# A four-layer graph network on one core: more weights in two parts, vectors by DMA, and layer 3's parts and copies in another order

### What is the reference?

```python
# layer 0: GAT, 8 heads of 768, then a second GAT over the 6144 columns
h = (x @ W1).reshape(n, 8, 768)                       # W1 768 x 6144
e = leaky_relu((h * a_src1).sum(-1)[src] + (h * a_dst1).sum(-1)[dst])
alpha = segment_softmax(e, dst)
h = elu(segment_sum(alpha * h[src], dst) + b1)        # per head
h2 = h @ W2                                           # W2 6144 x 768, one attention head on it
# layer 3: RGAT, 3 relations, 4 heads, ELU, then 3 relations, 1 head
xr = einsum('nd,rdf->rnf', x, W)                      # 3 x (768 x 768), twice
alpha = segment_softmax(leaky_relu((xr @ q)[type, dst] + (xr @ k)[type, src]), dst)
out = segment_sum(alpha * xr[type, src], dst) + b
x = layernorm(x + out)                                # ends the program
```

### What was edited?

It does five things.

- The vectors of all heads are loaded spread by DMA; the rows and the spreading by GpSimd are gone.
- In layer 0 the first W2 chunk of heads 2 to 5, and both of heads 6 and 7, go by parts; the output of the ELU for them gets parts of its own (`ehi`, `elo`). The last head's W2 goes half by half, first columns first.
- For heads 0 to 6 ScalarE adds the bias of the ELU as it reads the sums (`z_out`); VectorE did so before, and still does for head 7.
- In the loop over heads ScalarE's and VectorE's work is ordered anew around the parts.
- In layer 3 the parts of the second product's first chunk are made before the scores of the first, and ScalarE copies the transposed weights before the second half of the last product, not behind it. In layer 1 the transposes of one half of the nodes stand between the halves of a dense product, not behind it.

```diff
-        SPLIT += [(L0W1[i, a], h) for i in range(FIRST + 1, H0) for a in range(2) for h in range(2)]
+        for i in range(FIRST + 1, H0):
+            SPLIT += [(L0W1[i, a], h) for a in range(2) for h in range(2)]
+            if i - LAG >= W2FIRST:
+                SPLIT += [(L0W2[i - LAG, 0], h) for h in range(2)]
+        SPLIT += [(L0W2[H0 - 2, a], h) for a in range(2) for h in range(2)]
+        SPLIT += [(L0W2[H0 - 1, a], h) for h in range(2) for a in range(2)]
...
+                for g in (1, 2):
+                    if n == 3 * g + 2:
+                        load_arow(g)
...
+            def w2_half(g, a, h, n):
+
+                pe.wait_ge(ev("elu_lo"), elu_parts(g, a))
+                split_half(AC[:, h, 0:HALF], n, h, False, g == H0 - 1 and a == 1, ehi, elo)
...
-            w2(H0 - 2, 0, L0W2[H0 - 2, 0], False, False)
+            g = H0 - 2
+            w2_half(g, 0, 0, L0W2[g, 0])
             aggregate_T(H0 - 1)
-            w2(H0 - 2, 1, L0W2[H0 - 2, 1], False, False)
+            w2_half(g, 0, 1, L0W2[g, 0])
+            w2(g, 1, L0W2[g, 1], False, False)
             edge_transposes(0)
             edge_transposes(1)
...
-            w2_last(H0 - 1, L0W2, last_edges)
+            g = H0 - 1
+            for h in range(2):
+
+                for a in range(2):
+                    w2_half(g, a, h, L0W2[g, a])
+                if h == 0:
+                    edge_transposes(2)
+                    edge_transposes(3)
...
+            def z_out(g):
+
+                act.wait_ge(ev("summed"), g + 1)
+                act.wait_ge(ev("elu"), g)
+                for k in range(KT):
+                    c = g * KT + k
+                    ins = act.activation(tmp[:, 0, k * P:(k + 1) * P], block_of(TP, k), ACT.Identity, bias=biasT[:, c:c + 1])
+                ins.then_inc(ev("z"), 1)
+
+            def elu_hi(g, a):
+
+                act.wait_ge(ev("elu"), g + 1)
+                if g > W2FIRST:
+                    if a == 1 and g == H0 - 1 or a == 0:
+                        act.wait_ge(used, L0W2[g - 1, a] + 1)
+                act.activation(half(ehi, a), half(elbuf(g), a), ACT.Copy).then_inc(ev("elu_hi"), 1)
...
-            for g in range(3, H0):
+            for g in range(3, H0 - 1):
                 turned_out(g - 1)
-                if g < H0 - 1:
-                    hi_chunk(L0W1[g + 1, 0])
+                if g - LAG >= W2FIRST:
+                    hi_chunk(L0W2[g - LAG, 0])
+                hi(L0W1[g + 1, 0], 0)
                 h_out(g, L0W1[g, 1])
-                if g < H0 - 1:
-                    hi_chunk(L0W1[g + 1, 1])
+                hi(L0W1[g + 1, 0], 1)
+                z_out(g - 1)
+                hi(L0W1[g + 1, 1], 0)
                 elu_exp(g - 1)
                 expo(g)
...
+                hi(L0W1[g + 1, 1], 1)
+                if g - 1 >= W2FIRST:
+                    elu_hi(g - 1, 0)
...
+            def zmin(g):
+                dve.wait_ge(ev("z"), g + 1)
+                done(dve.tensor_scalar(tmp[:, 1, :], tmp[:, 0, :], 0.0, None, ALU.min), "zmin")
...
-            for g in range(3, H0):
-                if g < H0 - 1:
-                    lo_chunk(L0W1[g + 1, 0])
+            for g in range(3, H0 - 1):
+                if g - LAG >= W2FIRST:
+                    lo_chunk(L0W2[g - LAG, 0])
+                lo(L0W1[g + 1, 0], 0)
                 dots(g)
-                if g < H0 - 1:
-                    lo_chunk(L0W1[g + 1, 1])
-                elu_in(g - 1)
+                lo(L0W1[g + 1, 0], 1)
                 scores(g)
+                zmin(g - 1)
+                lo(L0W1[g + 1, 1], 0)
+                weights(g)
+                lo(L0W1[g + 1, 1], 1)
                 elu_end(g - 1)
-                weights(g)
+                if g - 1 >= W2FIRST:
+                    elu_lo(g - 1, 0)
...
+                act.wait_ge(ev("xr_half"), 1)
+                act.activation(half(G[:, r, :], 0), HP[:, 0, 0:HALF], ACT.Copy).then_inc(ev("xr_out"), 1)
             act.wait_ge(ev("turned2"), 1)
             act.activation(weight3_T(H3)[:, 0:2 * P], AC[:, 1, 0:2 * P], ACT.Copy).then_inc(ev("turned2_out"), 1)
+
+            act.wait_ge(ev("qk_out"), 5)
+            act.activation(half(G[:, REL - 1, :], 1), HP[:, 1, 0:HALF], ACT.Copy).then_inc(ev("xr_out"), 1)
...
             lo(L3W[1, 2, 0], 1)
             lo(L3W[1, 2, 1], 1)
+            for h in range(2):
+                lo(L3W[2, 0, 0], h)
             scores3(1)
...
-            for g in SPREAD:
-                pool.wait_ge(ev(f"vrow{g}"), 32)
-
-                pool.wait_ge(ev("weights"), 1)
-                for j in range(2):
-                    pool.partition_broadcast(arow(g)[j], vrow(g)[j]).then_inc(ev("vectors"), 1)
-                pool.wait_ge(ev("vectors"), 2 * g)
```

More of the change, by code:

```diff
@@ L37 @@
 FIRST = 2
+W2FIRST = 2
 LAG = 2
@@ L164, in build @@
         xlo = parts[:, 4 * CHUNK + D:4 * CHUNK + 2 * D]
+        ehi = parts[:, 4 * CHUNK + 2 * D:4 * CHUNK + 3 * D]
+        elo = parts[:, 4 * CHUNK + 3 * D:4 * CHUNK + 4 * D]
         ohk = bias[:, 0:4, :].rearrange("p a b -> p (a b)").bitcast(BF16).rearrange("p (t n) -> p t n", t=ET)
@@ L283, in arow @@
             return [G[:, 2 * (g % 3) + j, 0:width(g)] for j in range(2)]
-        SPREAD = (1, 2, 3)
         def loads_of(g):
[L289 to L294, removed]
+            return g // 3 + 1
         def hbuf(g):
@@ L329, in chunk_part, with elu_parts @@
         def chunk_part(n):
-            return 0 if n in [L1D["out_W", 0]] + [L0W1[i, 0] for i in range(H0)] + [L3W[y, r, 0] for y in (1, 2) for r in range(REL)] else 1
+            return 0 if n in [L1D["out_W", 0]] + [L0W2[i, 0] for i in range(H0)] + [L0W1[i, 0] for i in range(H0)] + [L3W[y, r, 0] for y in (1, 2) for r in range(REL)] else 1
+        def elu_parts(g, a):
+            if g < H0 - 2:
+                return g - W2FIRST + 1
+            return H0 - 2 - W2FIRST + 2 * (g - (H0 - 2)) + a + 1
         def first_halves(k):
@@ L363, in load_arow @@
             def load_arow(g):
[L364 to L367, removed]
                 if g < G0F:
@@ L384, in _ @@
             for n in range(N):
-                for g in range(4, G0F + 1):
+                for g in range(3, G0F + 1):
                     if n == L0W1[g - 3, 1] + RAW + 2:
@@ L438, in _ @@
                     sp.dma_start(bst[64 + KT:64 + 2 * KT, :], rows_of("L1_gnn_agg_b2")).then_inc(ev("ld_bst"), 16)
-                if n in (2, 3, 4):
-                    load_arow(n - 1)
+                for g in (1, 2):
+                    if n == 3 * g + 2:
+                        load_arow(g)
                 if n == 20:
@@ L461, in wait_chunk, with dense @@
                 pe.wait_ge(raw_landed[n % RAW], 16 * (n // RAW + 1))
-            def dense(outs, left, n, kts, start, stop, mid=None, halves_out=None):
+            def dense(outs, left, n, kts, start, stop, mid=None, halves_out=None, between=None):
                 k, c = shape_of(n)
@@ L485, in dense, with split_half @@
                         last.then_inc(ev(halves_out), 1)
+                    if between and i == 0:
+                        between()
                 last.then_inc(used, 1)
-            def split_half(o, n, h, start, stop, late=None):
+            def split_half(o, n, h, start, stop, left_hi=xhi, left_lo=xlo, late=None):
                 k = SPLIT.index((n, h))
@@ L500, in split_half @@
                     for j in range(m):
-                        product(xhi, hi_of(k), j, j == 0, False)
+                        product(left_hi, hi_of(k), j, j == 0, False)
                     for j in range(m):
-                        product(xhi, lo_of(k), j, False, False)
+                        product(left_hi, lo_of(k), j, False, False)
                     pe.wait_ge(ev(late[0]), late[1])
                     for j in range(m):
-                        last = product(xlo, hi_of(k), j, False, j == m - 1)
+                        last = product(left_lo, hi_of(k), j, False, j == m - 1)
                 else:
                     for j in range(m):
-                        product(xhi, hi_of(k), j, j == 0, False)
-                        product(xhi, lo_of(k), j, False, False)
-                        last = product(xlo, hi_of(k), j, False, j == m - 1)
+                        product(left_hi, hi_of(k), j, j == 0, False)
+                        product(left_hi, lo_of(k), j, False, False)
+                        last = product(left_lo, hi_of(k), j, False, j == m - 1)
                 if h == 0:
@@ L598, in w2 @@
                     pe.wait_ge(ev("cnt_out"), 1)
+                if (n, 0) in SPLIT:
+                    for h in range(2):
+                        w2_half(g, a, h, n)
+                    return
                 if a == 0:
@@ L713, in _ @@
             turn(H0 - 1)
-            w2(H0 - 2, 0, L0W2[H0 - 2, 0], False, False)
+            g = H0 - 2
+            w2_half(g, 0, 0, L0W2[g, 0])
             aggregate_T(H0 - 1)
-            w2(H0 - 2, 1, L0W2[H0 - 2, 1], False, False)
```

(115 more changed lines are left out.)

### What did one profiled run look like?

One profiled execution on the slowest core, in us unless ns is written; L12 is line 12 of the kernel. 1 busy time (PEld: TensorE's weight loads), 2 busy tenths in 40 slices (PEclk: granted clock), 3 DMA queues, 4 the chain that ended last, 5 costly groups with the idle time before them and its releaser, 6 DMA issues.

```text
span 439.4 us, 5594 instructions
## 1 busy us (share of the span) xinstructions
PE 414.5 (94%) x2082; PEld 324.6 (74%) x2082; DVE 262.1 (60%) x559; ACT 161.8 (37%) x232; POOL 16.2 (4%) x25
## 2 busy tenths in 40 slices
PE   6997999999999999999999999998999989988983
PEld 3574778877866766886699989995465679987952
DVE  3977796678343579874254451152685656468755
ACT  2133534424112324641178861101134227374411
POOL 1090000000000000000000000000000000000000
PEclk9998999999999999999999969999999999999999
DMA  8999999999986508999990004494999939400001
GB/s 289 372 400 401 399 395 392 380 388 357 358 283 229 215 1 311 375 401 369 402 344 1 1 0 145 145 312 160 280 344 341 396 119 324 179 1 1 0 0 37
DMA packets 40766, 108.15 MB, mean 246 GB/s; under 512 B 4266, under 2 KB 4887, under 8 KB 40484
## 3 DMA queue, kind: packets, MB, share of 16 engines
q1 hardware_dynamic: 40308, 107.78, 67.1%
q10 hardware_dynamic: 432, 0.02, 0.1%
HBM read 107.40 MB, written 0.39 MB: 245 GB/s over the span
## 4 chain that ended last, share of the span: by engine, by line
PE 63%; issue 20%; DVE 8%; DMA 3%; ACT 2%; SPq 2%; POOL 0%; POOLq 0%; DVEq 0%; ACTq 0%
PE AC L483 14%; PE HP L497 6%; PE HP L483 5%; PE AC L770 5%; DMA raw<-L_gnn_W_dram 3%; PE AC L619 3%; PE TP L592 3%; PE SB L896 2%; PE AC L850 2%; PE HP L880 2%; PE TP L880 2%; PE SB L483 2%; PE TP L841 2%; PE AC L759 2%; PE AC L497 1%
## 5 line engine op out<-in xcount | busy, mean ns | idle before, releaser
L1452 DVE TENSOR_TENSOR parts<-raw,parts 128x1152 fp32r<-128x1152 f32 x46 | 61.4, 1377 | 21.7 <-ACT parts L1101 21.3
L483 PE MATMUL AC<-raw,elT 128*128 128x384 f32 x216 | 74.3, 495 | 0.0
L497 PE MATMUL HP<-parts 128*128 128x384 f32 x306 | 58.2, 343 | 1.7 <-DVE parts L1452 1.4
L483 PEld LDWEIGHTS AC<-raw,elT 128*128 128x128 f32 x216 | 40.4, 194 | 25.2 <-issue 2.2
L497 PEld LDWEIGHTS HP<-parts 128*128 128x128 f32 x306 | 52.8, 188 | 4.2 <-DVE parts L1452 2.0
L1101 ACT ACTIVATE parts<-raw 128x1152 fp32r<-128x1152 f32 x46 | 51.1, 1157 | 7.1 <-PE HP L497 5.1
L483 PE MATMUL HP<-raw,xT 128*128 128x384 f32 (+1 forms) x108 | 41.8, 534 | 0.3 <-ACT xT L1090 0.3
L483 PEld LDWEIGHTS HP<-raw,xT 128*128 128x128 f32 x108 | 19.7, 190 | 16.2 <-issue 9.1
L1483 DVE CUSTOM_DVE_ANT_0 tmp<-Hs,G 128x768 f32<-128x768 f32 (+1 forms) x24 | 22.1, 923 | 13.4 <-ACT Hs L1139 12.8
L1159 ACT ACTIVATE tmp<-tmp 128x768 f32<-128x768 f32 (+1 forms) x12 | 9.3, 772 | 47.3 <-DVE tmp L1517 47.3
L1757 DVE TENSOR_TENSOR parts<-tmp,parts 128x768 fp32r<-128x768 f32 x16 | 15.3, 958 | 18.0 <-ACT parts L1292 18.0
(11 more groups left out here) (261 smaller groups left out, 647.5 us busy)
## 6 DMA issues: line engine op xcount, KB each, us to landing
raw<-L_gnn_W_dram SPq DMA_DIRECT2D x42, 1152.0 KB, 11.0
raw<-L_gnn_W_type_dram SPq DMA_DIRECT2D x12, 1152.0 KB, 6.6
raw<-L_gnn_W_dram SPq DMA_DIRECT2D x16, 768.0 KB, 6.1
raw<-L_gnn_msg_W_dram SPq DMA_DIRECT2D x6, 1152.0 KB, 16.3
raw<-L_gnn_agg_W_dram SPq DMA_DIRECT2D x4, 1152.0 KB, 11.2
G<-L_gnn_a_src_dram SPq DMA_DIRECT2D x7, 384.0 KB, 9.0
G<-L_gnn_a_dst_dram SPq DMA_DIRECT2D x7, 384.0 KB, 11.3
raw<-L_gnn_W_dram SPq DMA_DIRECT2D x6, 384.0 KB, 6.5
```

Of the source, the lines that this page charges most:

```text
L483: last = pe.matmul(o, left(kt), w[:, j, a:b], start=start and j == 0, stop=stop and j == k - 1)
L497: return pe.matmul(o, x[:, kt * P:(kt + 1) * P], w[:, j, :], start=start and first, stop=stop and final)
L1452: dve.tensor_tensor(lo_of(k), half_of(k), hi_of(k).bitcast(F32), ALU.subtract).then_inc(ev("lo_made"), 1)
```

### How long did it take before?

| | |
|---|---|
| median of 3 runs | 439.05 us (438.9 to 439.92) |
| the profiled execution | 441.67 us, span 439.4 us |
| TensorE busy | 414.5 us, 94% of the span |
| VectorE busy | 262.1 us, 60% |
| ScalarE busy | 161.8 us, 37% |
| mean granted TensorE clock | 0.987 of full speed |
| DMA rate, 20 to 50 us | 400 GB/s |
| DMA rate, 90 to 120 us | 359 to 373 GB/s |
| `hi` of a half chunk (L1101), mean | 1.157 us on ScalarE |
| `lo` of a half chunk (L1452), mean | 1.377 us on VectorE |
| dot product of a head (L1483), mean | 0.923 us, two per head |

### What was expected?

TensorE was taken to set layer 0's pace from about 52 us, a VectorE chain from 24 to 52 us. Gains of 4.4 + 4.8 + 2.7 = 11.9 us, less 2 us for DMA, gave 10 us: 429 us, between 424.5 and 434.5.

### What happened to the run time?

Faster: a run takes 1.5% less time than it did.

The changed kernel takes 430.33 us (median of 4 runs, 429.57 to 434.82), beside 438.98 us before (4 runs, 436.89 to 439.92): 8.65 us less. The ratio is 0.9845, with a 95% interval of 0.9805 to 0.9886. The profiled execution took 429.68 us, with a span of 427.9 us, beside 439.4 us in the profile before.

What follows compares the result with a forecast made beforehand.

Steps and rivals of the forecast that it cites:

- The parts of W2: Layer 0: eight W2 chunks at 3.12 us instead of 3.87 save 6.0 us, less 1.2 us for stalls: 4.8 us.
- The price per chunk: Layer 0: a W2 chunk takes 3.87 us from the raw weights and 3.12 us from its parts.
- the period: Layer 0: one head follows the other in 14.9 us, where it was 15.66 us before.
- VectorE would just fit: A head in layer 0: six subtractions of 1.36 us and some 5.5 us other work, 13.7 us of 14.9.
- the allowance for stalls at the end: End of layer 0: parts of heads 6 and 7 and the ELU come one after the other, 1.2 us taken off.
- The early chain: Layer 0, 24 to 52 us: waits of 2.4 and 0.3 us and 1.7 us of slow matmuls go, 4.4 us.
- 2 us for the DMA: DMA stretch already at 400 GB/s: 2.4 MB more, 6 us of transfers, of which 2 us reach TensorE.
- Layer 3: Layer 3: reordered copy removes most of a 1.70 us wait, earlier parts give 1.1 us; together 2.7 us.
- The other side: Four half-chunk slots with VectorE over 90% lengthen each head 1 to 2 us, late vectors delay first heads: 443 us; chance 0.07.

### Why was the prediction right, and where its terms were off?

The forecast was 429 us in a range of 424.5 to 434.5, and 430.33 was measured: direction and range held. That the total came so near is in part luck: at a like clock the change is worth about 7 us (spans of 427.8 and 427.9 us beside 434.2 to 435.2), against the 10 us of the forecast, two of whose three terms were too large, and 0.9 us came from layer 1, which the forecast left out. The main cause is less work and less waiting on TensorE: W2 chunks of layer 0 multiplied from parts, at 3.12 us in place of 3.87, and three waits taken out of layer 3. The transposes of a head's attention weights, its turn, mark where a head stands on TensorE. With all W2 of layer 0 multiplied straight again, and nothing else undone, the stretch from the turn of head 3's weights to the end of layer 0 took 78.20 us instead of 75.02 and the kernel 434.81 us in place of 430.33. With layer 3's parts made late again and its copies in the old order, the stretch from the transposes before layer 3 to the end took 81.65 us instead of 78.77 and the kernel 435.69 us. These 3.2 and 2.9 us, and 0.9 us in layer 1, are nearly the whole gain at an equal clock.

**The parts of W2, forecast 4.8 us, measured 3.2.** The price per chunk was right, 3.87 us straight and 3.12 us from parts, and so was the period: from head 3 to head 6 the turns of the weights follow each other in 14.92, 14.99 and 15.05 us where 14.9 was forecast. The forecast that VectorE would just fit held as well. In windows of one head each (busy time of PE, PEld, DVE, ACT, POOL, then granted clock, DMA share, GB/s) the changed kernel shows

```profile
66.01:80.93 14.92, 14.92 (x82) 13.29 (x81) 12.71 (x21) 10.10 (x16) 0.00 (x0) 1.00 1.03 402
80.93:95.92 14.99, 14.99 (x82) 13.24 (x81) 13.01 (x21) 10.51 (x17) 0.00 (x0) 1.00 1.02 390
95.92:110.97 15.05, 15.05 (x82) 13.23 (x81) 13.31 (x22) 10.51 (x17) 0.00 (x0) 1.00 1.03 395
```

with VectorE busy for 12.7 to 13.3 us of a head, where 13.7 was forecast, and TensorE never idle. The step that failed is the allowance for stalls at the end, 1.2 us, where 2.6 us were lost. Four of the eight chunks lie there. They should save 3.0 us, and with these four alone straight again the stretch from the turn of head 6's weights to the end of layer 0 took 30.47 instead of 30.06 us, so they saved 0.4. The rest went mostly into waits for VectorE (0.82 us for the weights, which now stand behind parts, 0.58 and 0.20 us for parts), which the kernel with these four straight doesn't have, and by the starts of its matmuls some 0.8 us into chunks multiplied in smaller pieces: where no next head has to be prepared, the last ELU and its parts are a chain that TensorE has nothing to hide behind.

**The early chain, forecast 4.4 us less 2 us for the DMA, so 2.4 us.** The 1.9 us that the two profiles show between the weights of head 0 and of head 2 are about the 1.7 us by which a low clock had lengthened twelve matmuls before (5.74 against 4.04 us in the same view); at an equal clock some 0.2 us is left. The forecast counted that 1.7 us as part of its gain, but such a low clock comes and goes between runs: behind the like wait before head 2's weights the changed kernels showed it in three of five profiles. The second step that failed is that the waits were taken off one by one: the forecast removed 2.4 us before head 1's weights and 0.3 us before head 2's, and the second grew to 2.37 us, of which 0.82 us stayed even with no vectors to load. Head 2's dot product waited 5.33 us for its vectors behind the weights in the queue. The 2 us allowed for the 2.4 MB were right: with none loaded or spread for heads 1 to 3 (they took head 0's), the stretch from head 0's weights to head 2's took 22.88 instead of 24.78 us. Loading head 2's vectors three chunks earlier didn't help, since the next W1 chunk then came 2.5 us later, at 39.82 instead of 37.36 us, and TensorE waited 2.76 us. With GpSimd spreading them again the stretch took 24.26 us. So GpSimd's company costs 1.4 us there and the bytes 1.9 us: moving the spreading to the DMA swapped the one for the other, at no gain. The bias on ScalarE did gain, by about 0.7 us: it is all that sets the 24.26 us apart from the 26.69 us before the change, less the 1.7 us of the low clock.

GpSimd's company on VectorE is plain in the rows: the same dot product took 1.66 us with it and 0.96 without. The Trainium skill, page "GPSIMD Engine Reference", section "Key points", says that GpSimd shares its SBUF interfaces with VectorE, with contention for VectorE instructions in a 2-port mode or with two SBUF inputs, as this one has; the traces agree. The minimum, with one input, slowed as well: 1.39 and 1.13 us beside GpSimd, 0.56 us without.

**Layer 3, forecast 2.7 us, measured 2.85.** All three waits of TensorE (1.70, 0.63 and 0.57 us) went, but for 0.24 us of the last; with layer 3 put back they returned. ScalarE could make the first chunk's parts in a gap of 4.83 us in which it had waited for TensorE before.

**Not in the forecast.** In layer 1 the transposes of half the nodes now stand between two halves of a product, which hides a wait of 0.58 us for their copy: the stretch is 0.86 us shorter in the trace. No run isolated it. And the profile before had two stretches at a low clock that the profile after hasn't, 1.7 us at 37 us and 2.7 us in layer 1. With them the two spans differ by 11.5 us, where the medians differ by 8.65 us and the terms at an equal clock come to about 7.

**The other side, forecast at 443 us,** would have needed heads 1 to 2 us longer than the 15.66 us before. The alternation of ScalarE and VectorE through four slots stayed inside 15.05 us.

### What carries over to other kernels?

When one wait on a chain is removed, look at the next instruction of the same kind: its data may come from a queue that is already full, and the wait reappears there. Bytes added to a DMA stretch that runs at its rate could be moved about in it here but not hidden; price them against making the data elsewhere (1.9 us against 1.4 here). Cheaper work on the engine that sets the pace paid nearly in full inside the steady loop (2.8 of 3.0 us for four chunks), and hardly at its end (0.4 of 3.0 us), where the preparation of the last pieces becomes the chain.

### What did the runs show of the hardware?

- A wait of TensorE of about 2.4 us costs more than itself in some runs and not in others. The same wait before head 2's weights (2.35 to 2.76 us) was followed by 18 matmuls in 4.94, 4.87 and 4.92 us in three kernels (layer 3 put back; head 2's vectors issued earlier; the W2 of heads 6 and 7 straight), with the granted clock at 0.70 to 0.88 from 48 to 56 us, and by the same 18 in 3.37 us in two others (the changed kernel; all W2 of layer 0 straight). Before the change, 2.38 us before head 1's weights were followed by twelve matmuls in 5.74 us in place of 4.04. In the two kernels with a wait of 0.8 us before head 2's weights the clock stayed at 1.00 there, in one of them also behind a wait of 1.17 us.
- The low clock in layer 1 came behind short waits near 250 us that every kernel has (0.18 and 0.58 us each time); it showed in five of eight profiles, and cost 1.2 to 2.7 us.
- The queue moved 390 to 402 GB/s over three heads of some 15 us each in layer 0. The Trainium skill, page "DMA: Bandwidth & Descriptors", section "Where 436 GB/s comes from", holds that for transfers from HBM a limit of about 358 GB/s per core binds, beside a measurement of 425 GB/s. Here, with one core at work, the rate stayed above 358 GB/s, and the measurement decides.
